# Two row maxima ahead of rotation and normalising on VectorE, and the input transposes at the start of their head, in an attention and expert kernel

**Trace summary.** How to read it: one execution, slowest core, us unless ns; L and a number is a source line. 1 busy time by engine, 2 the same in 40 slices (tenths; PEclk the granted TensorE clock), 3 DMA queues, 4 the chain that set the end, 5 groups by cost and what they waited for, 6 DMA issues and landing times.

```text
span 1195.3 us, 21335 instructions
## 1 busy us (share of the span) xinstructions
PE 1045.6 (87%) x6536; PEld 880.4 (74%) x6537; DVE 821.9 (69%) x1811; ACT 587.7 (49%) x1691; POOL 514.0 (43%) x611
## 2 busy tenths in 40 slices
PE   2877989988988988988988999865899999988988
PEld 1855777877877877867877877764688888866866
DVE  3583876786776886776887787788544444457988
ACT  2033775676776775766775787545111111111322
POOL 2044373273273273373273373515433333316664
PEclk9577997998998998998998999665899999999999
DMA  9522131130141130130120114143454555449998
GB/s 258 245 88 55 36 27 28 45 44 21 48 30 32 52 39 19 54 37 19 54 38 10 28 19 141 37 143 97 150 164 161 165 160 167 160 155 300 387 360 297
DMA packets 66938, 130.55 MB, mean 109 GB/s; under 512 B 13992, under 2 KB 23368, under 8 KB 65640
## 3 DMA queue, kind: packets, MB, share of 16 engines
q1 hardware_dynamic: 49280, 93.66, 26.0%
q0 software_dynamic: 17584, 35.94, 10.9%
HBM read 76.67 MB, written 52.90 MB: 108 GB/s over the span
## 4 chain that ended last, share of the span: by engine, by line
PE 57%; DVE 17%; ACT 11%; issue 5%; POOL 4%; DMA 3%; SPq 2%; POOLq 0%; another core or an unknown queue 0%; DVEq 0%; ACTq 0%
PE O L801 7%; PE work L676 6%; PE sg L973 6%; PE sg L975 5%; PE sg L974 5%; PE work L693 4%; DVE PT L1356 4%; ACT PT L1082 4%; PE work L694 3%; PE work L695 3%; PE cb L676 3%; DVE NM L1337 3%; PE sg L762 3%; DVE DP L1501 2%; PE sg L763 2%
## 5 line engine op out<-in xcount | busy, mean ns | idle before, releaser
L1082 ACT ACTIVATE PT<-sg,NM 128x512 f32<-128x512 f32 (+3 forms) x256 | 135.0, 534 | 186.8 <-DVE NM L1337 186.8
L801 PE MATMUL O<-V,CTS 128*128 128x64 f32 x1280 | 180.2, 284 | 0.0
L577 POOL TENSOR_SCALAR KG<-KRX,onehot 24x512 fp32r<-24x512 f32 x64 | 127.5, 2003 | 120.3 <-PE sg L779 117.5
L801 PEld LDWEIGHTS O<-V,CTS 128*128 128x128 f32 x1280 | 173.5, 205 | 2.3
L1356 DVE SCALAR_TENSOR_TENSOR PT<-GT,RR,PT 128x512 f32<-128x512 f32 (+3 forms) x256 | 171.4, 690 | 2.3
L1337 DVE TENSOR_REDUCE NM<-sg 128x1 f32<-128x512 f32 (+3 forms) x256 | 115.8, 473 | 42.4 <-PE sg L764 38.6
L1093 ACT ACTIVATE GT<-sg,NMG 128x512 f32<-128x512 f32 (+3 forms) x256 | 135.7, 541 | 10.8 <-PE sg L779 10.1
L1207 ACT ACTIVATE XGTH<-work 128x512 fp32r<-128x512 f32 x72 | 43.1, 599 | 189.9 <-PE work L676 189.9
L762 PE MATMUL sg<-K,QT 128*128 128x512 f32 (+3 forms) x256 | 106.0, 414 | 26.6 <-ACT PT L1082 24.4
L1681 DVE TENSOR_SCALAR stage<-sg,GG 128x512 f32<-128x512 f32 x72 | 54.0, 751 | 108.7 <-PE sg L975 55.5
L973 PE MATMUL sg<-DPH,XGTH 128*128 x288 | 121.7, 423 | 5.6 <-DVE XGTL L1670 5.2
(11 more groups left out here) (230 smaller groups left out, 2531.6 us busy)
## 6 DMA issues: line engine op xcount, KB each, us to landing
y_d<-stage SPq DMA_DIRECT2D x72, 256.0 KB, 2.0
X<-in_L_attn_x SPq DMA_DIRECT2D x32, 256.0 KB
xn_d<-XN SPq DMA_DIRECT2D x32, 256.0 KB, 2.0
upd_d<-CTS SPq DMA_DIRECT2D x8, 1024.0 KB, 11.1
stage<-upd_d SPq DMA_DIRECT2D x16, 512.0 KB, 4.8
FA<-ao_d SPq DMA_DIRECT2D x32, 256.0 KB, 5.1
FX<-in_L_attn_x SPq DMA_DIRECT2D x32, 256.0 KB, 4.8
out<-FO SPq DMA_DIRECT2D x32, 256.0 KB, 4.5
```

The lines of the kernel that those rows point to most:

```text
L577: pool.tensor_scalar(KG[g % 2][0:24, :], KRX[n % 2][0:24, :], onehot[0:24, h:h + 1], None, ALU.mult) \
L801: last = pe.matmul(O[:, i, :], CTS[:, g % 2, o:o + P], V[:, n % 3, j, h // REP, :], start=j == 0, stop=j == i)
L1082: act.activation(PT[g % 2][:, OFF[i]:OFF[i] + w], SG[bank][:, at_:at_ + w], ACT.Exp, bias=NM[:, g % 2, i:i + 1], accum_out=LS[:, g % 2, 0, ...
```

**Starting point.**

| | before |
|---|---|
| median of 3 runs | 1189.38 us (1187.5 to 1195.67) |
| the profiled execution's own time | 1196.98 us |
| its span in the profile | 1195.3 us |
| TensorE matmuls busy | 1045.6 us, 87% |
| VectorE busy | 821.9 us, 69% |
| ScalarE busy | 587.7 us, 49% |
| GpSimd busy | 514.0 us, 43% |
| granted TensorE clock, mean | 0.916 |

**Reference program.**

```python
xn = _layernorm(x)                       # x: (8, 512, 512)
# attention: 8 heads of 64, 2 KV heads, causal
q, k, v = heads(xn @ Wq), heads(xn @ Wk), heads(xn @ Wv)
q, k = _apply_rope(q, cos, sin), _apply_rope(k, cos, sin)
k, v = repeat(k, 4), repeat(v, 4)
scores = where(causal, q @ k.T * scale, NEG)
out = softmax(scores) @ v
qp = einsum('bhtd,hd->bht', q[..., :3], dirs)
kp = einsum('bhsd,hd->bhs', k[..., :3], dirs)
geo = where(causal, qp[..., :, None] * kp[..., None, :], NEG)
geo_out = softmax(geo) @ v
out = out + scales * (geo_out - out)
s = merge(out) @ Wo
# experts: top 2 of 8, each expert a dense W plus 4096 scattered updates
logits = clip(xn @ gate_w.T, -50, 50)
top_w, top_idx = top_k(logits, 2); rw = softmax(top_w)
weighted = (softmax(expert_atom_weights) @ atoms) * sigmoid(importance)
vals = einsum('tk,tks->ts', rw, weighted[top_idx])
g = silu(xn @ W.T + segment_sum(xn[:, cols] * vals, rows).T)
return x + s * g
```

**Change tried.** On TensorE the scores of tile 2 of head g + 2 are made in step g, right behind those of tile 3 and ahead of the query projection, instead of at the start of step g + 1. transpose_x moves from late in its step to just behind the rank-one scores of tile 3, ahead of the query transposes; the turn of the two `work` banks changes with it. On ScalarE x_columns moves forward, and the copies of the earlier projections (take_q, take_rest) and x_columns go ahead of the first copy of transposed weights. On VectorE the maxima of tiles 3 and 2 of head g + 2 are taken in step g, ahead of rotate and normalise, and low_x goes ahead of the last two combinations.

```diff
--- before.py
+++ after.py
@@ -61,6 +61,9 @@
 
 def _step_uses(g):
     uses = []
+    t = tile_at(g, R_XT)
+    if t is not None:
+        uses += [("xt", t)]
     if 0 <= g < NG - 2:
         uses += [("qt", g + 2)]
     for v, r in ((0, R_K0), (1, R_K1)):
@@ -72,9 +75,8 @@
         uses += [("tk", n), ("tq", n)]
     if route_at(g) is not None:
         uses += [("route", route_at(g))]
-    t = tile_at(g, R_XT)
     if t is not None:
-        uses += [("xt", t), ("pa", t)]
+        uses += [("pa", t)]
     t = tile_at(g, R_PB)
     if t is not None:
         uses += [("pb", t)]
@@ -821,11 +823,13 @@
             def step(g):
 
                 ahead, now, behind = 0 <= g < NG - 1, g >= 0, g > 0
+                x = tile_at(g, R_XT)
                 if behind:
                     values(g - 1, 3)
                 if ahead:
-                    scores(g + 1, "s2")
                     rank_one(g + 1, "g3")
+                if x is not None:
+                    transpose_x(x)
                 if behind:
                     values(g - 1, 2)
                 if ahead:
@@ -850,17 +854,15 @@
                     geo_rows(n)
                 if route_at(g) is not None:
                     route_counts(route_at(g))
-                t = tile_at(g, R_XT)
-                if t is not None:
-                    transpose_x(t)
                 if ahead:
                     rank_one(g + 1, "g01")
                 if now:
                     weight_rows(g, 2)
                 if -1 <= g < NG - 2:
                     scores(g + 2, "s3")
-                if t is not None:
-                    project_q(t)
+                    scores(g + 2, "s2")
+                if x is not None:
+                    project_q(x)
                 t = tile_at(g, R_PB)
                 if t is not None:
                     project_rest(t)
@@ -1107,14 +1109,17 @@
                     exp_scores(g + 1, 3)
                     exp_scores(g + 1, 2)
                     exp_rank_one(g + 1, 3)
-                if now:
-                    take_weights(g, 0)
                 t = tile_at(g - 1, R_XT)
                 if t is not None:
                     take_q(t)
                 t = tile_at(g - 1, R_PB)
                 if t is not None:
                     take_rest(t)
+                t = tile_at(g, R_XT)
+                if t is not None:
+                    x_columns(t)
+                if now:
+                    take_weights(g, 0)
                 if ahead:
                     exp_scores(g + 1, 1)
                     exp_scores(g + 1, 0)
@@ -1131,9 +1136,6 @@
                 n = batch_at(g, R_GEO)
                 if n is not None:
                     geo_copies(n)
-                t = tile_at(g, R_XT)
-                if t is not None:
-                    x_columns(t)
                 if ahead:
                     exp_rank_one(g + 1, 1)
                     exp_rank_one(g + 1, 0)
@@ -1509,13 +1511,8 @@
                 ahead, now, behind = 0 <= g < NG - 1, g >= 0, g > 0
                 if now:
                     inverse_sums(g)
-                if ahead:
-                    row_max(g + 1, 3)
-                if now:
                     ratios(g)
                     combine(g, 3)
-                if ahead:
-                    row_max(g + 1, 2)
                 n = batch_at(g, R_GEO)
                 if n is not None:
                     geo_columns(n)
@@ -1524,16 +1521,19 @@
                 if ahead:
                     row_max(g + 1, 1)
                     row_max(g + 1, 0)
+                t = tile_at(g, R_XT)
+                if t is not None:
+                    low_x(t)
                 if now:
                     combine(g, 1)
                     combine(g, 0)
                 if route_at(g) is not None:
                     take_counts(b)
-                t = tile_at(g, R_XT)
-                if t is not None:
-                    low_x(t)
                 if behind:
                     take_values(g - 1)
+                if -1 <= g < NG - 2:
+                    row_max(g + 2, 3)
+                    row_max(g + 2, 2)
                 t = tile_at(g, R_ROPE)
                 if t is not None:
                     rotate(t)
```

**Effect.** Run time went up by 2.9%.

The changed kernel takes 1221.8 us (1221.05 to 1225.4) against 1188.44 us: ratio 1.0291, 95% interval 1.0248 to 1.0335. It is slower by 33 us, where 25 us less were forecast. The profiled executions took 1221.05 and 1196.98 us, so their traces show 24 us of it.

A forecast was written before the change was run, and what follows sets the result against it. The prediction took TensorE to bound the stage of heads: 1189.4 us, minus 33 for waits, plus 12 for lost slack and the shared PSUM bank, minus 4 for the clock, about 1164 us, range 1144 to 1186 us.

The forecast's parts named there:

- TensorE bounds the stage: Stage of heads: TensorE is busy 282 of 312 us, so only 30 us can be won there, about twice that overall.
- the 590 us taken for them: Length the prediction took for the whole stage of heads, about 590 us.
- The waits for the low half of x, for copies ahead of the transposes of x, and for the late maximum go: TensorE in the heads: waits of 6.6, 6.3 and 4.4 us vanish, 17.3 us in 312, about 33 us in all.
- a wait of 8.3 us ahead of other transposes that the forecast kept: TensorE's 8.3 us wait before the other transposes, in 312 us, was expected to remain.
- VectorE holds rotation and normalising until the scores are there: Heads: next head's first weights lose slack, and QT transposes share a PSUM bank with the projection; together 12 us lost.
- the forecast's scale of 590/312: Factor from the 312 us profiled to the whole stage of heads, used to turn 17.3 us into about 33.
- The strongest way to the other side: Combined weights come late, TensorE loses 1.6 us in each of 28 pairs of heads; slower by over 1% had chance 0.11.
- The clock adds a little: TensorE in the heads: fewer waits may raise the granted clock and save 4 us.
- the stretch with the 1.1 us wait: Profile stretch before the change where the granted clock was 0.73 against 0.98 elsewhere, given as grounds for the clock gain.

**Why the prediction was wrong.**

The forecast was 1164 us, 25 us faster; the kernel took 1221.8 us, 33 us slower than 1188.4. **The main cause: taking the maxima of tiles 3 and 2 ahead of rotation and normalising shifts VectorE's combinations of softmax weights into GpSimd's subtractions of low halves, which hold them up.** A head's four combinations take 3.68 us instead of 2.84 (2.27 nearly undisturbed), TensorE waits for them 22.7 us in 312, where it had not waited, and its clock falls twice in eight heads instead of once. The loss arrives by that clock more than by the sum of the waits: of the 24 us between the two traces, 15 are TensorE's busy time for the same 6536 matmuls (1045.6 to 1060.5 us) and 9 are idle time. With the maxima behind rotation and normalising, and all else as changed, the kernel took 1189.8 us. With the subtractions cut to a thirtieth of their columns the changed kernel took 1176.5 us and the old one 1162.8 us, 14 us apart instead of 33; in batches 1 to 6 of the traces, counted from 0, the loss shrank from 19.3 to 3.1 us.

Point by point:

- *TensorE bounds the stage, so only its waits can be won.* Right, but only one side of it: its clock can be lost as well. In the same 312 us TensorE was 281 us busy instead of 282 and did 1982 matmuls instead of 2073. The heads' steps also reach further than the 590 us taken for them: from 121.7 us to past 803.7 us in the trace before.
- *The waits for the low half of x, for copies ahead of the transposes of x, and for the late maximum go, 33 us.* The first and the third went (6.6 and 4.4 us in 312), and so did most of a wait of 8.3 us ahead of other transposes that the forecast kept (0.8 left). The second did not: the transposes of x waited 7.5 us instead of 6.3, now for ScalarE's copy of the gates. With the early transposes, copies and low half alone, and the maxima in their old places, the kernel took 1182.3 us, ratio 0.987, so this half of the change is worth 16 us.
- *VectorE holds rotation and normalising until the scores are there, some 1.2 us, priced at 12 us together with the new turn of banks.* **This is the term that failed.** With the early scores and maxima alone the kernel took 1235.2 us, 3.1% or 36 us more; on top of the early transposes they cost 1.0291 / 0.9867 = 1.043, about 51 us by these ratios (40 us between the two medians, which come from different sets of runs). The delay was priced as lost slack; TensorE came to wait 22.7 us in 312 for the combined weights, 43 us by the forecast's scale of 590/312, where 12 were put. What the delay did was move VectorE's list against GpSimd's: VectorE normalises, GpSimd raises the variance to its power, scatters, and then subtracts the low halves, while VectorE goes on to combine. Before, in one of four pairs of heads, the subtractions ended before the next combinations (the two took 0.75 and 0.61 us); after, they start 0.9 us into that step, and the two take 4.07 us. In the other odd steps two combinations in a row meet both subtractions, in one those of tiles 3 and 2 (4.18 us for a pair that takes 1.28 alone), in two those of tiles 1 and 0 (2.94 and 3.52 us for a pair that takes 0.74). Before, it was mostly one combination, of 2.0 to 2.5 us. Over all 256 combinations the time above the undisturbed one is 67 us in the changed kernel and 37 before (an estimate, from each shape's undisturbed time). The trace before had shown the sign of it, a combination of 384 columns of 2.5 us beside others of 0.61.
- *The strongest way to the other side: VectorE is late with the combined weights, 45 us, 1202 us.* Near in mechanism: TensorE's new wait for combined weights, 22.7 us in 312, makes those 43 us. It was held for unlikely, and reckoned against a gain of 33 us that was only 16. It named the wait for the maxima as the source of the lateness; with the subtractions cut that wait stood at 65.7 us in 312, and batches 1 to 6 lost 3.1 us instead of 19.3. So in those batches the wait costs little without the collision. That it costs nothing is not shown, as the 9 us that the early transposes alone win there are missing too.
- *The clock adds a little, 4 us won.* It went the other way: the granted clock in those 312 us fell from 0.96 to 0.91, with a second fall in each batch behind waits for combinations, and the projection's 512-column matmuls took 489 ns in the mean instead of 424. In batches 1 to 5 TensorE was busy 12 us longer for the same work and idle 2 us longer, so this term, with its sign turned, carries most of the loss there; the waits' sum hardly changed, their place did. The reading behind the term was wrong as well: in the stretch with the 1.1 us wait (559.9 to 561.0 us) the clock had fallen at 558.2, ahead of it (granted 1.00 up to 558.1, 0.50 from 558.2 to 559.9).

What stays open: 14 us of the distance remain with the subtractions cut. About 7 us of them lie in the last batch (84.1 against 77.3 us), where VectorE builds expert weights behind the maxima; with the old order for that batch alone its time fell from 85.8 to 74.7 us in the trace, but the whole kernel only from ratio 1.029 to 1.025, within the intervals. That the kernel with maxima behind normalising ties with the old one, and does not keep the 16 us of the transposes, fits its last two batches, 9 us longer than before; this too is read from traces, not isolated. The move of the maxima shortens their wait and the collision together, and cutting the subtractions gives VectorE slack of any kind, so the exact share of the collision is open; that it is the larger part in batches 1 to 6 rests on the cut.

**What to carry to other kernels.**

Before moving work in VectorE's list, look at what GpSimd runs at the same moment, and at what VectorE instruction launches it: here a maximum, which reads PSUM, stood under a GpSimd subtraction for nothing (0.54 to 0.56 us), while an elementwise instruction on two SBUF tiles grew from 0.61 to 3.46 us. A group whose instructions of one shape differ several times in duration is a sign of a collision already there, and it can be worth more than the waits around it: here cutting GpSimd's subtractions made the old kernel 2.9% faster (that run leaves out part of the computation, so a true repair may win less). Where two engines' lists run in step, a delay of 1 us is not simply 1 us less slack; it decides which operations meet. And sum TensorE's busy time for the same work beside its waits: equal waits in other places can cost it its clock.

**What the runs showed of the hardware.**

A VectorE combination with two SBUF inputs took 0.61 us for 384 columns alone and 1.76 to 2.52 us when it started under the first of GpSimd's subtractions and met the second (13 of 13 in the trace before). A maximum of 384 columns, which reads PSUM, took 0.54 to 0.56 us under the same subtraction, as long as elsewhere. The Trainium skill (SBUF — State Buffer, "Who interferes with whom") says that a VectorE instruction with two SBUF inputs contends with a GpSimd instruction that reads SBUF, and one with at most one SBUF input outside the two-port modes does not; these rows agree. It would also have GpSimd's product KG, which reads SBUF, hold up combinations. The trace before shows that in part. Six combinations of 256 columns that started 0.1 us behind the start of KG took 0.88 us instead of 0.47; ten of 512 columns that started 1.4 us or more behind it took 0.75 us each, the undisturbed time. In the changed kernel some that started about 1 us behind it were held up as well (384 columns 1.03 us instead of 0.61), so the distance alone does not decide it. Here, from the kernel before, are both cases, KG and the pair of combinations of tiles 1 and 0, which takes 0.73 us undisturbed:

```profile
332.70 2.04 POOL L577 TENSOR_SCALAR KG<-KRX,onehot 24x512 fp32r<-24x512 f32 x1
333.78 0.73 DVE L1356 SCALAR_TENSOR_TENSOR PT<-GT,RR,PT 128x256 f32<-128x256 f32 x2
...
345.21 1.58 POOL L577 TENSOR_SCALAR KG<-KRX,onehot 24x512 fp32r<-24x512 f32 x1
345.31 1.14 DVE L1356 SCALAR_TENSOR_TENSOR PT<-GT,RR,PT 128x256 f32<-128x256 f32 x2
```

Its harm is small: of the 37 us above the undisturbed times before, 2 stand under KG alone, and 8 of the 67 after; nearly all the rest stands under the subtractions.

TensorE's clock fell from 2.4 to 1.2 GHz, 5.5 us into a step in which it had by then waited twice, 0.48 and 1.38 us, and had been busy otherwise (granted clock 0.72 over the 12.2 us of the step); in the same step before the change it waited once, 1.35 us, and the clock stayed at 1.00. So the length of one wait did not decide it. The Trainium skill (TensorE: Matmul & The Clock Gate, "What's actually happening") says that a clock gate sets these two levels by how busy TensorE has recently been; the direction agrees.
